# First attention written out batch by batch, and stage-end stores waited for by their readers

**Profiler page.** The page is one execution under the profiler, slowest core; times in us unless marked ns, Lnnn a source line. Parts: engine busy times, 40 slices in busy tenths (PEclk is TensorE's granted clock), DMA queues, the critical chain, the costliest instruction groups (busy, mean ns, idle before and its releaser), DMA issues. The chain is left out here.

```text
span 3020.4 us, 66567 instructions
## 1 busy us (share of the span) xinstructions
PE 2817.9 (93%) x24484; PEld 2418.1 (80%) x24484; DVE 1668.7 (55%) x3349; ACT 1601.8 (53%) x3442; POOL 253.4 (8%) x345
## 2 busy tenths in 40 slices
PE   7979999999999999999999987999999999399999
PEld 5878877877787778777878876989898888399998
DVE  4336656665666566656656664453535353366664
ACT  2536656655565556555656653433333333277775
POOL 0000000000000000000000000111111212122221
PEclk8989999999999999999999987999999999699999
DMA  7731212121212112121212103331313130655552
GB/s 248 247 116 31 58 30 58 30 58 30 53 35 53 36 41 47 34 54 30 58 30 58 26 7 108 115 82 57 88 50 88 49 76 28 158 146 149 165 149 73
DMA packets 238290, 230.52 MB, mean 76 GB/s; under 512 B 131283, under 2 KB 197203, under 8 KB 237524
## 3 DMA queue, kind: packets, MB, share of 16 engines
q1 hardware_dynamic: 238038, 226.68, 27.3%
HBM read 176.67 MB, written 49.97 MB: 75 GB/s over the span
## 5 line engine op out<-in xcount | busy, mean ns | idle before, releaser
L1013 DVE TENSOR_REDUCE a_nmax<-a_ps 100x1 f32<-100x722 f32 x512 | 459.6, 903 | 135.8 <-PE a_ps L767 133.0
L904 ACT ACTIVATE a_pr<-a_ps,a_nmax 100x722 f32<-100x722 f32 x512 | 440.3, 861 | 22.5 <-DVE a_nmax L1013 17.3
L749 PE MATMUL a_ps<-wv_hl,a_cT 128*128 128x512 f32 (+1 forms) x1728 | 437.0, 400 | 0.0
L780 PE MATMUL a_ps<-ident,a_pr 100*128 100x100 f32 (+1 forms) x3072 | 369.7, 258 | 5.1 <-ACT a_pr L904 2.7
L1021 DVE COPY a_pT<-a_ps 128x300 f32<-128x300 f32 x512 | 239.4, 468 | 240.5 <-PE a_ps L780 239.2
L749 PEld LDWEIGHTS a_ps<-wv_hl,a_cT 128*128 128x128 f32 (+1 forms) x1728 | 304.0, 182 | 71.7 <-issue 0.3
L780 PEld LDWEIGHTS a_ps<-ident,a_pr 100*128 100x128 f32 (+1 forms) x3072 | 296.8, 141 | 64.7 <-issue 46.4
L895 ACT ACTIVATE a_pT<-a_ps 128x300 f32<-128x300 f32 x512 | 215.9, 422 | 195.4 <-PE a_ps L780 194.1
L1297 PE MATMUL t_ring<-t_zT,t_w 128*128 128x320 f32 x1920 | 295.8, 309 | 2.0 <-issue 1.9
L1297 PEld LDWEIGHTS t_ring<-t_zT,t_w 128*128 128x128 f32 x1920 | 288.7, 188 | 9.7 <-issue 2.7
L1303 PE MATMUL t_acc<-t_w,t_h_hl 128*128 128x512 f32 x1200 | 292.0, 395 | 0.0
(11 more groups left out here) (158 smaller groups left out, 3854.7 us busy)
## 6 DMA issues: line engine op xcount, KB each, us to landing
cn<-in_ctx_dram SPq DMA_DIRECT2D x32, 960.0 KB
b_cn<-in_ctx_dram SPq DMA_DIRECT2D x32, 960.0 KB
t_w_raw<-W_scaled SPq DMA_DIRECT2D x80, 256.0 KB, 2.7
queries<-q_q_hl SPq DMA_DIRECT2D x16, 800.0 KB, 6.0
a_qn<-queries SPq DMA_DIRECT2D x64, 200.0 KB, 5.1
a_qn<-queries SPq DMA_DIRECT2D x128, 100.0 KB, 5.2
folded_queries<-t_wide SPq DMA_DIRECT2D x10, 960.0 KB, 12.4
b_tq<-folded_queries SPq DMA_DIRECT2D x64, 150.0 KB
```

Source lines behind the costliest of these rows:

```text
L749: last = nc.tensor.matmul(out[0:rows_of(t), :], cT[b.par][:, x, k, P * t:P * t + rows_of(t)], keep.wv_hl[:, y, k, :], start=(k, x, y) == ( ...
L780: last = nc.tensor.transpose(turned_half(h, n)[0:rows_of(t), at0:at0 + N], pr[:, h % 4, P * t:P * t + rows_of(t)], keep.ident[0:N, 0:N])
L904: nc.scalar.activation(pr[:, h % 4, :].rearrange("n (c m) -> n c m", c=2), scores(h % 2), ACT.Exp, bias=nmax[:, b.par, h:h + 1], accum_out ...
L1013: nc.vector.tensor_reduce(nmax[:, b.par, h:h + 1], scores(h % 2), AX.XY, ALU.max, negate=True).then_inc(max_ready, 1)
```

**Old kernel.**

| what | value |
|---|---|
| time, median of 3 runs | 3016.04 us (3014.47 to 3022.2) |
| profiled execution: its own time | 3022.17 us |
| profiled execution: span | 3020.4 us |
| mean granted clock of TensorE | 0.96 |
| PE busy | 2817.9 us, 93% of the span |
| PE weight loads busy (overlap PE) | 2418.1 us, 80% |
| DVE busy | 1668.7 us, 55% |
| ACT busy | 1601.8 us, 53% |
| POOL busy | 253.4 us, 8% |
| DMA, instruction queue | 217 packets, 3.56 MB |
| DMA, data queue | 226.68 MB, 27.3% of 16 engines' span |

**Task.**

```python
def _L0_xattn_ref(x, xf, ...):          # 16 heads of 32
    q = (x @ Wq + bq); k = (xf @ Wk + bk); v = (xf @ Wv + bv)
    scores = jnp.einsum('bhqd,bhkd->bhqk', q * SCALE, k)
    attn = jnp.einsum('bhqk,bhkd->bhqd', softmax(scores), v)
    out = attn.transpose(0, 2, 1, 3).reshape(B, Tx, D) @ Wo + bo
    h = layer_norm(out) * ln_g + ln_b
    h = gelu(h @ W1 + b1, approximate=False)
    return x + out + h @ W2 + b2

def _L1_xattn_ref(q_feat, kv_feat, ...):  # one head of 512
    q = layer_norm(q_feat) @ Wq.T + bq
    k = layer_norm(kv_feat) @ Wk.T + bk
    v = layer_norm(kv_feat) @ Wv.T + bv
    return q_feat + softmax(q @ k.T) @ v @ Wd.T + bd
```

**Change tried.** In the first attention the loop is gone: each engine's program for a batch is written out for all 32 batches, with all counts as constants. The waits for stores leave the stage ends of the first attention and of the token stage; their semaphores live on in the next stage, which waits for them ahead of the first load that reads what was stored. In the token stage three tiles that are stored late (`xb`, `wide`, `cs`) are allocated last. In the second attention, SyncE loads contexts 0 to 2 ahead of the folded queries, and TensorE waits for the folded B (`b_loaded`) ahead of the first product that reads it.

```diff
@@ attention_phase
     def there(b):
-        return not isinstance(b.n, int) or 0 <= b.n < B
+        return 0 <= b.n < B
...
-        tail_zeroed, stored = s.sem("a_tail_zeroed"), s.sems("a_stored", 2)
+        tail_zeroed, stored = s.sem("a_tail_zeroed"), keep.attn_stored
...
         def all_batches(eng, batch):
-            for early in (Batch(-1, 0), Batch(-1, 1), Batch(0, 0), Batch(0, 1)):
-                batch(early)
-            with eng.Fori(1, B // 2 - 2) as pair:
-                batch(Batch(pair, 0))
-                batch(Batch(pair, 1))
-            for late in range(B - 4, B + 1):
-                batch(Batch(late // 2, late % 2))
+            for n in range(-2, B + 1):
+                batch(Batch(n // 2, n % 2))
...
             all_batches(sp, batch)
-            for par in range(2):
-                sp.wait_ge(stored[par], 16 * (B // 2))
@@ tokens_phase
-        wide = s.sb("t_wide", [P, 2, DC, TOK], F32R)
         zT = s.sb("t_zT", [P, 2, DC, TOK], F32R)
-        xb, ob = s.sb("t_xb", [P, TG, D]), s.sb("t_ob", [P, TG, D])
+        ob = s.sb("t_ob", [P, TG, D])
...
-        cs = s.sb("t_cs", [P, TG])
+        xb, wide, cs = s.sb("t_xb", [P, TG, D]), s.sb("t_wide", [P, 2, DC, TOK], F32R), s.sb("t_cs", [P, TG])
...
-        t_stored, x_stored, c_stored = s.sem("t_t_stored"), s.sem("t_x_stored"), s.sem("t_c_stored")
+        t_stored, x_stored, c_stored = keep.t_stored, keep.x1_stored, keep.c_stored
...
+            def attention_stored(g):
+                for par in range(2):
+                    batches = -(-TOK // d.N) if isinstance(g, int) and g == 0 else d.B
+                    sp.wait_ge(keep.attn_stored[par], 16 * ((batches + 1 - par) // 2))
+
             def load_at(g, k):
                 if k == 0:
                     wait(sp, rows_done, g * TG)
+                    attention_stored(g)
...
             store_x1(GROUPS - 1)
-            sp.wait_ge(x_stored, 16 * GROUPS)
-            sp.wait_ge(c_stored, 16 * GROUPS)
-            sp.wait_ge(t_stored, 32 * GROUPS)
@@ attention1_phase
             def load_queries(b):
+                if isinstance(b.n, int) and b.n == 0:
+                    sp.wait_ge(keep.t_stored, 32 * groups)
+                    sp.wait_ge(keep.c_stored, 16 * groups)
...
             def load_x1(b):
+                if isinstance(b.n, int) and b.n == 0:
+                    sp.wait_ge(keep.x1_stored, 16 * groups)
...
-            load_ctx(QuadBatch(0, 0))
-            load_queries(QuadBatch(0, 0))
-            load_ctx(QuadBatch(0, 1))
+            for slot in range(3):
+                load_ctx(QuadBatch(0, slot))
+            for slot in range(3):
+                load_queries(QuadBatch(0, slot))
             sp.dma_start(bw[:].bitcast(F32), keep.B_dram.rearrange("h (c p) n -> p h c n", p=P)).then_inc(b_loaded, 16)
-            load_x1(QuadBatch(0, 0))
-            for slot in range(1, 3):
-                load_queries(QuadBatch(0, slot))
+            for slot in range(3):
                 load_x1(QuadBatch(0, slot))
-            for slot in range(2, 4):
-                load_ctx(QuadBatch(0, slot))
+            load_ctx(QuadBatch(0, 3))
...
             def final(b):
+                pe.wait_ge(b_loaded, 16)
                 pe.wait_ge(uT_lo, b.n + 1)
...
-            pe.wait_ge(b_loaded, 16)
             for k in range(TC):
                 fill(QuadBatch(0, 0), k)
@@ cross_attention_kernel
+        keep.attn_stored = s.sems("attn_stored", 2)
+        keep.t_stored, keep.x1_stored, keep.c_stored = s.sem("t_stored"), s.sem("x1_stored"), s.sem("c_stored")
```

More of the change, by code:

```diff
@@ L684, in batch @@
             def batch(b):
-                if not isinstance(b.n, int) or b.n >= -1:
+                if b.n >= -1:
                     load_ctx(moved(b, 3))
@@ L703, in wait_landing @@
                         place, period = len(PLAN) - 1, period.prev()
-                    if isinstance(period.n, int) and period.n < -2:
+                    if period.n < -2:
                         return
@@ L1660, in load_ctx @@
                 sp.dma_start(cn[b.slot][0:LAST, MT - 1, :], src[whole:M, :]).then_inc(ctx_loaded[b.slot], 16)
+            groups = B * N // (5 * P)
             def load_queries(b):
+                if isinstance(b.n, int) and b.n == 0:
+                    sp.wait_ge(keep.t_stored, 32 * groups)
+                    sp.wait_ge(keep.c_stored, 16 * groups)
                 wait(sp, scores_done, b.n - 3)
```

**Forecast.** The prediction took TensorE to bound the first attention, losing time where the loop of two batches closes. Loop 68, first attention's end 3 and token stage's end 6 made 77 us off 3016: 2939 us, 8 times in 10 between 2924 and 2957.

**After the run.** Change in run time: -2.4%.

The kernel takes 2943.35 us after the change (median of 4 runs, 2940.36 to 2955.32) against 3015.95 us before (4 runs, 3014.47 to 3022.2): 72.6 us less, a ratio of 0.9763 with a 95% interval of 0.9732 to 0.9793. The profiled execution after is the fastest of its four, with a span of 2938.6 us; the one before, with 3020.4 us, was the slowest of its own. So the two traces lie 81.8 us apart, more than the medians.

A forecast was written before the change was run, and what follows sets the result against it.

The forecast's parts named there:

- The loop, said to lose 68 to 70 us: First attention, closing of the two-batch loop: 13 x 3.9 + 12 x 1.6 = 70 us lost, counted as 68.
- The standstill as TensorE's own: First attention, where the loop closes: TensorE stands still 3.67 us, put down to "issue", not to another engine.
- Written-out code that cannot be fetched fast enough, the way to 3070 us: First attention: a 5 us fetch stall in each of 26 more written-out batches costs 130 us; chance of slower 0.03.
- The stage ends, put at 3 + 6 = 9 us: Store waits gone: 3 us at the first attention's end, 6 us at the token stage's end.
- a standstill of 15: Token stage's end, x1 store to next stage's first load: 15 us go, 6 kept, as context loads queue behind stores.
- where the folded B is waited for: Second attention: the changed place of this wait was taken as free, like which buffer lies where.
- The sum: Whole kernel: 68 + 3 + 6 = 77 us off 3016, giving 2939 us; chance of faster 0.95.

**Why the prediction was right.**

The main cause of the 72.6 us (3015.95 to 2943.35 us) is that TensorE no longer closes a loop in the first attention. At each of 12 edges of the loop of two batches it stood still for 3.2 to 3.7 us, while a 16 KB packet of its code was on its way, and ran the first work behind the gap at half its clock. The 26 batches from the second to the twenty-seventh took 1324.2 us with the loop and 1253.9 us without, 70.3 us less. With TensorE alone written out and the other engines still looped, the kernel took 2954.1 us against 3017.3; with the others written out and TensorE alone looped, 3017.0, no change.

Point by point:

- **The loop, said to lose 68 to 70 us.** Right, and for the stated reason: 70.3 us in the two traces. The count was made up differently. The prediction charged 13 rounds with 3.9 us and 12 following batches with 1.6 us, 51 and 19 us. The trace has 12 gaps of 41.8 us in all, since the last round leaves without one, and the batches behind them lost more than the one that was looked at. The batch behind the first gap took 49.8 us against 48.2, and so did that behind the second, but the other ten took 50.5 to 50.8 us, because the clock came back later: in the stretch that begins 4 us behind the gap the granted clock was 1.00 behind the first gap, but 0.86 behind the third. Together the batches behind the gaps lost 27 us. Two errors of about 8 us cancelled, so the closeness of 68 to 70.3 is in part luck.
- **The standstill as TensorE's own.** Right. The profile put it down to issue, a wait for nothing that its views show, and the pair of kernels in which TensorE and the other three engines were looped one without the other shows it: 67.9 of the 70.3 us come with TensorE's code alone.
- **Written-out code that cannot be fetched fast enough, the way to 3070 us.** It did not come. The list of TensorE's waits over all 26 batches has none for issue, and no batch took longer than 48.3 us. The straight code did not even need more fetching: 112 code packets of 16 KB over these batches, against 141 with the loop.
- **The stage ends, put at 3 + 6 = 9 us.** The mechanism was right, the size too high. With the stage ends alone changed, and the loop as before, the kernel took 3014.27 us against 3017.25, 3.0 us less (0.6 to 6.3 us by the interval). At the end of the first attention TensorE's pause up to the first projection fell from 16.5 to 14.6 us, 1.9 us where 3 were put. At the start of the second attention the prediction kept 6 us of a standstill of 15. The first context load goes out 15 us sooner behind the x1 store, but the stores' bytes are then still on their way, and two further contexts stand ahead of the queries. The DMA engines are busy 0.87 of that stretch before and 0.90 after. The first scores come 5.6 us sooner, near the 6, but TensorE then stands 7.72 us for the fourth context, which arrives only 53.6 - 50.6 = 3.0 us sooner, and the third batch's scores come 3.5 us sooner (5.2 in the profile of the kernel with the stage ends alone). The prediction also took it as free where the folded B is waited for. But before, TensorE's pause at that place, 38.85 us, ended with the folded B, and after, at 32.39 us, with the first context. How much of the 5.6 us comes from that no run separates.
- **The sum.** 77 us were predicted and 72.6 measured; the loop's 70.3 us and the stage ends' 3.0 make 73.3. The kernel with the loop out alone, its stage ends as before, gave only 61 us. In its profiled execution the loop's full 70 us are there, and 14.8 us more than in the whole change are spent in the token stage, whose program neither of them alters in what it computes or in what order: TensorE stopped there for 4.75 and 4.47 us, in two rounds of that stage's own loop, and ran at half its clock behind each stop. What sets the length of such stops is open. The runs of one kernel spread by as much: three of the whole change took 2940.4 to 2944.4 us and one 2955.3, three with the loop out alone 2955.7 to 2957.0 and one 2947.6.

What TensorE waits for at the edge is, by all that the trace's DMA packets show, its code: queue 8, which carries code, had 217 packets in all three kernels with TensorE in the loop of two batches and 188 in all three with TensorE written out, whatever the other engines did, and each of the 12 gaps holds a 16 KB packet of that queue and ends 1.7 to 1.9 us after it has landed. What fills these 1.7 to 1.9 us is not shown, and no run changed the fetching alone. The Trainium skill, in "Runtime: NRT & Kernel Launch", section "Instruction fetch mechanics", says that a taken branch to code outside a small window makes the engine fetch it by DMA first, while straight code is fetched ahead. The trace agrees, in these packets and in that straight code shows no stop. The Trainium skill's "Advanced Engine Details and Errata", section "Control Flow Timing", gives about 51 ns for a branch and 108 ns for one with a comparison; the edges here, at 3.1 to 4.8 us, are not explained by the branch instruction alone.

**What to carry to other kernels.**

On the engine that bounds a loop, read the gap at the loop's edge and compare the round behind it with straight code: here one edge cost 3.5 us of standstill and about 2.4 us behind it, mostly at half clock, and nearly all of it hung on the loop of that engine (67.9 of 70.3 us). Where writing all out is too much code, longer rounds give part of it: a loop of four batches in place of two won 36 of the 70 us that the batches lost. Moving a wait for stores past the start of the next loads gained far less here than the length of the wait, about 3 us of 15, because the DMA engines were nearly full in that stretch (0.87 before).

**What the runs showed of the hardware that was not expected.**

A loop can stop its engine elsewhere than at its edge. By one profile of each kernel, in the token stage, whose loop the change leaves as it is, TensorE stopped behind the first 34 products of a round in all three kernels that have TensorE in the loop of two batches in the stage before (0.48 to 1.66 us, in two rounds each), behind the first 12 products in two kernels with TensorE written out there (3.93 to 4.75 us), and not at all with the whole change or with the loop of four. 34 products end inside a chain without a wait. So the place of the stop goes with TensorE's code in another stage, but the whole change, written out too, shows that it need not stop. Unlike at the edges, no code packet is under way during these stops, and what they wait for is open. So a stage can move by 14.5 us, from 722.3 to 736.8 us, between two kernels that both leave it as it was (the loop of four, and the loop out alone).

The loop's edge costs twice: behind each of the gaps looked at, the granted clock stood at 0.50 to 0.57 for the next 4 us, where the same work without a gap ran at 1.00. Of the 5.9 us of an edge, 3.5 are the gap, and most of the other 2.4 are this: the batches behind the gaps lost 27 us in all, 2.3 for each.
